# Summing SiLU's two channel chunks on POOL, with one power for two blocks, in a graph and feed-forward kernel

## The chip, the cores and the metric

One core of one Trainium2 chip. The kernel is a single launch, and the metric is the device time of that launch in microseconds (us). The engines are PE (matrix products and transposes), DVE (vector), ACT (scalar functions), POOL (GpSimd) and SP, which issues transfers here. Each engine runs its instructions in the order in which the kernel lists them, and they wait for each other by semaphores.

## The reference

The input is 3125 nodes of 256 channels and 50,000 weighted edges. A graph layer comes first: each node's normalized row is added up over its edges, multiplied by weights and added to the node. What the change touches is the second part, 30 steps on each row:

```python
def step(h, _):
    h = h + 0.01 * jnp.tanh(h)
    h = h * jax.nn.sigmoid(h)
    h = _layernorm(h, ln_w, ln_b)      # mean and variance over the 256 channels, eps 1e-5
    h = jnp.einsum('bsc,dc->bsd', h, W) + b
    return (h, None)
...
x = x + _L0_ffn_ref(_layernorm(x, axis=-1)[None], L0_ffn_ln_w, L0_ffn_ln_b, L0_ffn_W, L0_ffn_b)[0]
```

The mean's product with W is folded into the weights ahead of time. A step therefore needs only the factor (variance + eps) to the power -1/2, and the variance is the mean of squares minus the square of the mean.

## The kernel before

The 3125 rows are cut into 28 tiles of 112, and four tiles make a block of 448 columns; there are 7 blocks (NG = 7). In the feed-forward part the channels lie on the partitions, in two chunks of 128 (KC = 2), so a block is 128 x 2 x 448 numbers. Step k of block g is number q = 7k + g, and every engine goes through the same list of slots q = 0 to 216. The middle 196 slots are a hardware loop of 14 iterations with 14 slots each. A function called with a lag b works in slot q on block q - b. A block is needed again 7 slots later.

What each engine does in a slot:

- PE: the product of chunk 0, then chunk 1 (`chunk`, six f16 matmuls of 448 columns each: the weights are split into a high and a low part, the data too). Then `column_sums` of block q-1: 16 f32 matmuls with SiLU and 16 with its squares, each into 32 output partitions. Then `spread_factors` of block q-3: four transposes that put the factor of each row into every partition. Last `sums_to_rows` of block q-1: the sums, which ACT has copied out of PSUM, are transposed so that rows lie on partitions. In the last 7 slots `last_rows` stands in place of `chunk`.
- ACT: tanh of chunk 0, the square of the means of block q-2, tanh of chunk 1, the copy `evict_sums` of block q-1, SiLU of both chunks, the squares of both in one instruction.
- DVE: the sum h + 0.01 tanh(h) of each chunk (`sum_u`), the variance of block q-2 between them, then two scalings of block q-4 by the spread factors (`normalize` in f32, `high_part` in f16).
- POOL: the power -1/2 of block q-2 on 112 x 4 numbers (`rstd_of`), then `low_part` of block q-4, the difference of the two scalings. In the first 7 slots it also adds a bias to the residual (`bias_residual`).

Small tensors `vstep` and `rstep` hold two blocks each; waits keep a block from overwriting one still in use. The profile names tiles by the memory they lie in: `gath` stands for tanh sums, squares and low part, `numT` for SiLU's result, `iota_f` for the high part, `work` for the normalized data.

Of the kernel before, what the change touches and what calls it, by code (L numbers as in the profile page):

```python
# [31 lines left out]
ALU = mybir.AluOpType  # L32
# [4 lines left out]
def gnn_ffn_kernel(nc, x, src, dst, edge_weight, w_self, w_neigh, gnn_bias, ln_w, ln_b, w_ffn, b_ffn, out):  # L37
# [34 lines left out]
    with ExitStack() as ctx:  # L72
        def sb(name, shape, dt=F32):
            return ctx.enter_context(nc.sbuf_tensor(name, shape, dt))

        def sem(name):
            return ctx.enter_context(nc.semaphore(name))
# [53 lines left out]
        zero_col = sb("zero_col", [128, 1])  # L131
        sums = sb("sums", [128, 2, P])
        mean2 = sb("mean2", [P, 2, GT])
        vstep = sb("vstep", [P, 2, GT])
        rstep = sb("rstep", [P, 2, GT])
        lnb_mat = sb("lnb_mat", [128, KC, P])
        st = sb("st", [P, NT, 6])
        mv = sb("mv", [P, NT, 2])
# [71 lines left out]
        s_tanh = [sem(f"tanh_chunk_{c}_ready") for c in range(KC)]  # L210
        s_u = [sem(f"u_chunk_{c}_ready") for c in range(KC)]
        s_silu = [sem(f"silu_chunk_{c}_ready") for c in range(KC)]
        s_sq = sem("squares_ready")
        s_sum2 = sem("column_sums_ready")
        s_sume = sem("column_sums_evicted")
# [54 lines left out]
        def lagged(q, d):  # L270

            return not isinstance(q, int) or 0 <= q - d < K_LAST

        def wait_block(eng, s, q, d):

            if not isinstance(q, int) or q - d >= 0:
                eng.wait_ge(s, q - d + 1 if isinstance(q, int) else q + (1 - d))  # L277
# [49 lines left out]
        def _(pool):  # L327
# [5 lines left out]
            nc.gpsimd.iota(iota_f[:], pattern=[[1, SPAN]], base=0, channel_multiplier=0,  # L333
                           allow_small_or_imprecise_dtypes=True).then_inc(s_cst, 1)
            nc.gpsimd.memset(mhalf[:], -0.5).then_inc(s_cst, 1)
            nc.gpsimd.memset(numT[:], 0.0).then_inc(s_num, 1)

            pool.wait_ge(s_ln1w, 16 * NG)
# [25 lines left out]
                nc.gpsimd.tensor_tensor(x_sb[:, rows_of(g), :], x_sb[:, rows_of(g), :],  # L364
                                        bff_bc[:, :].unsqueeze(1).broadcast_to([P, GT, C]), ALU.add).then_inc(s_xb, 1)

            def rstd_of(q, b, r):

                wait_block(pool, s_v, q, b)
                wait_block(pool, s_fac, q, b + 2)  # L370
                nc.gpsimd.tensor_tensor(rstep[:, r, :], vstep[:, r, :], mhalf[:, :], ALU.pow).then_inc(s_rs, 1)  # L371

            def low_part(q, b, g):
                wait_block(pool, s_hn, q, b)
                wait_block(pool, s_hi, q, b)
                nc.gpsimd.tensor_tensor(loT[:, g, :, :], hnT[:, g, :, :], hiT[:, g, :, :], ALU.subtract).then_inc(s_lo, 1)  # L376

            def slot(q, i):
                if isinstance(q, int) and q < NG:
                    bias_residual(q)  # L380
                if lagged(q, 2):
                    rstd_of(q, 2, (i - 2) % 2)
                if lagged(q, 4):
                    low_part(q, 4, (i - 4) % NG)

            pool.wait_ge(s_cst, 3)
            ffn_slots(slot, pool, layer_step)

        @block.scalar
        def _(act):  # L390
# [79 lines left out]
            def square_means(q, b, r):  # L470
                wait_block(act, s_sumT, q, b)
                wait_block(act, s_v, q, b + 2)
                nc.scalar.activation(mean2[:, r, :], psV.rearrange("p (j m) -> p j m", j=GT)[:, :, 0],
                                     ACT.Square).then_inc(s_m2, 1)

            def slot(q, i):
                live = lagged(q, 0)
                if live:
                    tanh_chunk(q, i, 0)
                if lagged(q, 2):  # L480
                    square_means(q, 2, (i - 2) % 2)
                if live:
                    tanh_chunk(q, i, 1)
                if lagged(q, 1):
                    evict_sums(q, 1, (i - 1) % 2)
                if live:
                    silu_chunk(q, i, 0)
                    silu_chunk(q, i, 1)
                    square_rows(q, i)

            ffn_slots(slot, act, layer_step)
# [2 lines left out]
        def _(dve):  # L494
# [145 lines left out]
                                        bias_bc[:, :], ALU.add).then_inc(s_selfe, 1)  # L640

            dve.wait_ge(s_pad, 6)
            dve.wait_ge(s_cst, 3)
            make_onehot(onehot[:, 0, :, :], 0, None, s_oh)
            for first, end, tiles in RUNS:
                with dve.Fori(first, end) as i:
# [87 lines left out]
            def normalize(q, b, r, g):  # L734
                wait_block(dve, s_fac, q, b)
                nc.vector.tensor_tensor(hnT[:, g, :, :], sT[:, g, :, :], factors(r), ALU.mult).then_inc(s_hn, 1)  # L736
# [1 line left out]
            def high_part(q, b, r, g):  # L738
                nc.vector.tensor_tensor(hiT[:, g, :, :], sT[:, g, :, :], factors(r), ALU.mult).then_inc(s_hi, 1)  # L739

            def variance(q, b, r):
                wait_block(dve, s_m2, q, b)
                wait_block(dve, s_rs, q, b + 2)
                nc.vector.scalar_tensor_tensor(out=vstep[:, r, :],  # L744
                                               in0=psV.rearrange("p (j m) -> p j m", j=GT)[:, :, 16],
                                               scalar=LN_EPS, in1=mean2[:, r, :], op0=ALU.add, op1=ALU.subtract).then_inc(s_v, 1)

# [7 lines left out]
            def slot(q, i):  # L755
                live = lagged(q, 0)
                if live:
                    sum_u(q, i, 0)
                else:
                    result(q - K_LAST, 0)  # L760
                if lagged(q, 2):
                    variance(q, 2, (i - 2) % 2)
                if live:
                    sum_u(q, i, 1)
                else:
                    result(q - K_LAST, 1)
                if lagged(q, 4):
                    normalize(q, 4, (i - 4) % 2, (i - 4) % NG)
                if lagged(q, 4):
                    high_part(q, 4, (i - 4) % 2, (i - 4) % NG)  # L770

# [3 lines left out]
        def _(pe):  # L775
# [43 lines left out]
            mm.then_inc(s_bff, 1)  # L819

            pe.wait_ge(s_fold, FOLDED + 2)
            pe.wait_ge(s_cst, 3)
            extra = pe.alloc_register("tensor_extra_windows")
            entry = [pe.alloc_register(f"tensor_entry_{n}") for n in range(2 * RG)]
            pe.reg_mov(extra, 0)
# [98 lines left out]

            def column_sums(q, b, r, g):

                wait_block(pe, s_sq, q, b)
                wait_block(pe, s_sume, q, b + 1)
                parts = [(src, row, c) for src, row in ((sT[:, g, :, :], 0), (sqT[:, r, :, :], 1)) for c in range(KC)]
                for n, (src, row, c) in enumerate(parts):  # L930
                    for j in range(GT):
                        mm = nc.tensor.matmul(psS[32 * j:32 * j + 32, :], ones_c[:, row, :], src[:, c, j * P:(j + 1) * P],  # L932
                                              start=(n == 0), stop=(n == len(parts) - 1), tile_position=(0, 32 * j))
                mm.then_inc(s_sum2, 1)

# [2 lines left out]
                wait_block(pe, s_v, q, b + 1)  # L938
                transpose(psV, sums[:, r, :], 128).then_inc(s_sumT, 1)

            def spread_factors(q, b, r):

                wait_block(pe, s_rs, q, b)
                wait_block(pe, s_hi, q, b + 2)
                for j in range(GT):
                    mm = transpose(psF[:, r, j * P:(j + 1) * P], rstep[:, r, j:j + 1].broadcast_to([P, 128]), P)
                mm.then_inc(s_fac, 1)

            def main(q, i, d):
# [6 lines left out]

            def slot(q, i):
                main(q, i, 0)
                main(q, i, 1)
                if lagged(q, 1):  # L960
                    column_sums(q, 1, (i - 1) % 2, (i - 1) % NG)
                if lagged(q, 3):
                    spread_factors(q, 3, (i - 3) % 2)
                if lagged(q, 1):
                    sums_to_rows(q, 1, (i - 1) % 2)

# [25 lines left out]
```

## Time and profile before

| What | Value |
|---|---|
| median of 3 runs | 1438.18 us (1435.86 to 1439.11) |
| profiled execution, its own time | 1436.68 us |
| span of that execution | 1434.5 us |
| PE busy, share of the span | 1258.0 us, 88% |
| DVE busy | 989.5 us, 69% |
| ACT busy | 772.8 us, 54% |
| POOL busy | 1013.8 us, 71% |
| mean granted clock of PE | 0.843 |

The span is what the profiler sees between the first and the last instruction; the execution's own time holds 2.2 us more around it. Busy shares are means over two very different stages: the gathers of the graph layer up to about 560 us, and the 30 steps after that.

### The profile page before, as it was taken

The numbers are of one execution on the slowest core, as the hardware profiler recorded it, in microseconds if no ns is written. First come the engines' busy times: TensorE is split into PE (matmuls) and PEld (weight loads), VectorE is DVE, ScalarE is ACT, GpSimd is POOL, SyncE is SP. The second block draws the span as 40 slices with busy tenths as digits, with TensorE's granted clock in tenths as the row PEclk, the third lists the DMA queues.
The fourth block names the chain that finished last, engine by engine and source line by source line (L and its number), as shares of the span: only waits on it lengthen the run. The fifth ranks groups of instructions, "written<-read, shape, count | busy, mean of one in ns | idle before, by whom it ended". The sixth has DMA issues, their size and how long they took to land.

```text
span 1434.5 us, 35398 instructions
## 1 busy us (share of the span) xinstructions
PE 1258.0 (88%) x12322; PEld 905.8 (63%) x12323; DVE 989.5 (69%) x2058; ACT 772.8 (54%) x1648; POOL 1013.8 (71%) x850
## 2 busy tenths in 40 slices
PE   0788878887888787499999999999999999999998
PEld 0677777777777775356655656655656655656567
DVE  6443333333333337588888888888888888888887
ACT  4100000000000005788888888888888888888883
POOL 2677777777777763587777777777777777777775
PEclk9955555555555559799999999999999999999999
DMA  7433333333333330000000000000000000000003
GB/s 193 120 105 106 107 105 106 107 105 106 107 105 106 107 93 0 1 2 1 0 0 0 0 0 0 0 0 0 0 0 0 0 0 0 0 0 0 0 1 91
DMA packets 31072, 63.65 MB, mean 44 GB/s; under 512 B 7343, under 2 KB 18436, under 8 KB 30980
## 3 DMA queue, kind: packets, MB, share of 16 engines
q0 software_dynamic: 18816, 51.41, 12.5%
q1 hardware_dynamic: 11738, 10.96, 2.7%
q14 instruction: 77, 0.63, 0.1%
q10 hardware_dynamic: 426, 0.40, 0.1%
q8 instruction: 15, 0.25, 0.1%
HBM read 56.33 MB, written 6.41 MB: 44 GB/s over the span
## 4 chain that ended last, share of the span: by engine, by line
PE 56%; issue 1%; DVE 0%; POOL 0%; ACT 0%; POOLq 0%; ACTq 0%; DVEq 0%
PE ps L904 32%; PE ps L932 13%; PE ps L777 10%; PE ps L920 1%; POOL rstep L371 0%; DVE gath L727 0%; ACT gath L449 0%; POOL x_sb L364 0%; ACT numT L457 0%; DVE iota_f L739 0%; DVE work L736 0%; DVE x_sb L752 0%; DVE vstep L744 0%; ACT gath L463 0%; POOLq L277 0%
## 5 line engine op out<-in xcount | busy, mean ns | idle before, releaser
L376 POOL TENSOR_TENSOR gath<-work,iota_f 128x896 f16<-128x896 f32 x210 | 398.0, 1895 | 218.0 <-DVE iota_f L739 218.0
L345 POOL DMA_INDIRECT gath<-ln_scratch,idx x392 | 371.3, 947 | 150.9 <-issue 142.3
L832 PE MATMUL ps<-onehot,gath 128*128 128x64 f32 x1568 | 343.3, 405 | 90.8 <-DVE onehot L627 55.4
L832 PEld LDWEIGHTS ps<-onehot,gath 128*128 128x128 f32 x1568 | 331.7, 315 | 111.7 <-DVE onehot L627 76.8
L904 PE MATMUL ps<-iota_f,w 128*128 128x448 f16 x1624 | 373.4, 352 | 4.5 <-POOL gath L376 4.5
L727 DVE SCALAR_TENSOR_TENSOR gath<-ps,b,gath 128x448 f32<-128x448 f32 x406 | 277.7, 684 | 99.0 <-ACT gath L449 85.7
L449 ACT ACTIVATE gath<-ps,bcol 128x448 f32<-128x448 f32 x406 | 254.6, 627 | 32.2 <-PE ps L904 10.0
L424 ACT COPY lnT<-ps 128x224 f32<-128x224 f32 x28 | 9.7, 346 | 458.2 <-PE ps L777 458.2
L904 PEld LDWEIGHTS ps<-iota_f,w 128*128 128x128 f16 x1624 | 155.5, 97 | 118.5 <-issue 6.7
L739 DVE TENSOR_TENSOR iota_f<-numT,ps 128x896 f16<-128x896 f32 x210 | 227.1, 1081 | 0.0
L736 DVE TENSOR_TENSOR work<-numT,ps 128x896 f32<-128x896 f32 x210 | 226.3, 1078 | 0.0
L457 ACT ACTIVATE numT<-gath 128x448 f32<-128x448 f32 x420 | 220.0, 574 | 0.6 <-DVE gath L727 0.2
L904 PE MATMUL ps<-gath,w 128*128 128x448 f16 x812 | 219.9, 352 | 0.0
L371 POOL TENSOR_TENSOR rstep<-vstep,mhalf 112x4 f32<-112x4 f32 x210 | 211.6, 1008 | 7.4 <-DVE vstep L744 7.4
L463 ACT ACTIVATE gath<-numT 128x896 f32<-128x896 f32 x210 | 199.5, 950 | 17.3 <-ACT numT L457 0.4
L633 DVE TENSOR_TENSOR numT<-numT,ps 128x128 f32 x196 | 56.4, 288 | 190.4 <-PE ps L832 190.3
L627 DVE TENSOR_SCALAR onehot<-iota_f,dstT,wT 128x64 f32<-128x64 f32 x394 | 108.5, 334 | 81.7 <-issue 70.1
L932 PE MATMUL ps<-numT,ones_c 128*32 128x112 f32 x3360 | 124.8, 266 | 19.7 <-ACT gath L463 19.7
L932 PEld LDWEIGHTS ps<-numT,ones_c 128*32 128x32 f32 x3360 | 73.8, 109 | 96.5 <-issue 75.4
L777 PE MATMUL ps<-ident,rstep 112*128 112x112 f32 x840 | 125.2, 271 | 2.2 <-POOL rstep L371 2.2
L904 PEld LDWEIGHTS ps<-gath,w 128*128 128x128 f16 x812 | 79.4, 98 | 74.2
L932 PE MATMUL ps<-gath,ones_c 128*32 128x112 f32 x3360 | 119.7, 260 | 0.0
(118 smaller groups left out, 868.5 us busy)
## 6 DMA issues: line engine op xcount, KB each, us to landing
gath<-ln_scratch,idx POOLq DMA_INDIRECT x392, 2.7
ln_scratch<-work SPq DMA_DIRECT2D x7, 448.0 KB, 5.8
x_sb<-in_x_dram SPq DMA_DIRECT2D x6, 448.0 KB, 11.5
out_dram<-x_sb SPq DMA_DIRECT2D x6, 448.0 KB
x_sb<-in_x_dram SPq DMA_DIRECT2D x1, 336.0 KB
out_dram<-x_sb SPq DMA_DIRECT2D x1, 336.0 KB
w_raw<-in_L_gnn_W_self_dram SPq DMA_DIRECT2D x1, 256.0 KB, 3.2
w_raw<-in_L_gnn_W_neigh_dram SPq DMA_DIRECT2D x1, 256.0 KB, 3.4
```

The costliest lines, as they stand in the source:

```text
L345: nc.gpsimd.indirect_dma_start(out=gath[:, r, :], out_offset=None, in_=ln1_dram[:, :], in_offset=bass.IndirectOffsetOnAxis(ap=idx[:, r:r + ...
L371: nc.gpsimd.tensor_tensor(rstep[:, r, :], vstep[:, r, :], mhalf[:, :], ALU.pow).then_inc(s_rs, 1)
L376: nc.gpsimd.tensor_tensor(loT[:, g, :, :], hnT[:, g, :, :], hiT[:, g, :, :], ALU.subtract).then_inc(s_lo, 1)
L449: nc.scalar.activation(uT[:, i % 2, c, :], psZ[:, (i % 2) * KC + c, 0:B], ACT.Tanh, bias=zero_col[:, 0:1] if first else bcol[:, c:c + 1], ...
L457: nc.scalar.activation(sT[:, i % NG, c, :], uT[:, i % 2, c, :], ACT.Silu, scale=1.0 / Y_SCALE).then_inc(s_silu[c], 1)
L727: nc.vector.scalar_tensor_tensor(out=uT[:, i % 2, c, :], in0=psZ[:, (i % 2) * KC + c, 0:B], scalar=zero_col[:, 0:1] if first else b100[:, ...
L736: nc.vector.tensor_tensor(hnT[:, g, :, :], sT[:, g, :, :], factors(r), ALU.mult).then_inc(s_hn, 1)
L739: nc.vector.tensor_tensor(hiT[:, g, :, :], sT[:, g, :, :], factors(r), ALU.mult).then_inc(s_hi, 1)
L777: return nc.tensor.transpose(o, i, ident[0:n, 0:n])
L832: mm = nc.tensor.matmul(psB[:, j % 2, c * W:(c + 1) * W], rows, onehot[:, j % 2, h, :], start=(h == 0), stop=(h == 1))
L904: mm = nc.tensor.matmul(psZ[:, (i % 2) * KC + d, 0:B], w16[:, wp, c, d * 128:(d + 1) * 128], (loT if part else hiT)[:, g, c, :], start=(n ...
L932: mm = nc.tensor.matmul(psS[32 * j:32 * j + 32, :], ones_c[:, row, :], src[:, c, j * P:(j + 1) * P], start=(n == 0), stop=(n == len(parts) ...
```

## The change

POOL adds the two channel chunks of SiLU into a new tensor `pairT` (128 x 448), in the slot after SiLU. The column sums on PE read `pairT` in place of the two chunks, 8 matmuls for the 16 of before; the 16 on the squares stay. POOL takes the power of two blocks in one instruction of 112 x 8 numbers, in every second slot; `vstep` and `rstep` become rings of 14 blocks, and the waits that guarded two buffers go. On ACT the square of the means moves from between the two tanh, with lag 2, to between SiLU and the squares, with lag 1. On DVE the variance moves from between the two sums, lag 2, to between the two scalings, lag 1. On PE the spreading of factors moves from behind the column sums, lag 3, to between the two chunks, lag 4. The low part goes from lag 4 to lag 5.

```diff
--- before.py
+++ after.py
@@ -131,8 +131,10 @@
         zero_col = sb("zero_col", [128, 1])
         sums = sb("sums", [128, 2, P])
         mean2 = sb("mean2", [P, 2, GT])
-        vstep = sb("vstep", [P, 2, GT])
-        rstep = sb("rstep", [P, 2, GT])
+        vstep = sb("vstep", [P, 2 * NG, GT])
+        rstep = sb("rstep", [P, 2 * NG, GT])
+        mhalf2 = sb("mhalf2", [P, 2, GT])
+        pairT = sb("pairT", [128, 2, B])
         lnb_mat = sb("lnb_mat", [128, KC, P])
         st = sb("st", [P, NT, 6])
         mv = sb("mv", [P, NT, 2])
@@ -210,6 +212,7 @@
         s_tanh = [sem(f"tanh_chunk_{c}_ready") for c in range(KC)]
         s_u = [sem(f"u_chunk_{c}_ready") for c in range(KC)]
         s_silu = [sem(f"silu_chunk_{c}_ready") for c in range(KC)]
+        s_pair = sem("chunk_pair_summed")
         s_sq = sem("squares_ready")
         s_sum2 = sem("column_sums_ready")
         s_sume = sem("column_sums_evicted")
@@ -333,6 +336,7 @@
             nc.gpsimd.iota(iota_f[:], pattern=[[1, SPAN]], base=0, channel_multiplier=0,
                            allow_small_or_imprecise_dtypes=True).then_inc(s_cst, 1)
             nc.gpsimd.memset(mhalf[:], -0.5).then_inc(s_cst, 1)
+            nc.gpsimd.memset(mhalf2[:], -0.5).then_inc(s_cst, 1)
             nc.gpsimd.memset(numT[:], 0.0).then_inc(s_num, 1)
 
             pool.wait_ge(s_ln1w, 16 * NG)
@@ -364,11 +368,16 @@
                 nc.gpsimd.tensor_tensor(x_sb[:, rows_of(g), :], x_sb[:, rows_of(g), :],
                                         bff_bc[:, :].unsqueeze(1).broadcast_to([P, GT, C]), ALU.add).then_inc(s_xb, 1)
 
-            def rstd_of(q, b, r):
+            def rstd_pair(q, b, e):
 
                 wait_block(pool, s_v, q, b)
-                wait_block(pool, s_fac, q, b + 2)
-                nc.gpsimd.tensor_tensor(rstep[:, r, :], vstep[:, r, :], mhalf[:, :], ALU.pow).then_inc(s_rs, 1)
+                nc.gpsimd.tensor_tensor(rstep[:, e:e + 2, :], vstep[:, e:e + 2, :], mhalf2[:, :, :], ALU.pow).then_inc(s_rs, 2)
+
+            def chunk_pair(q, b, r, g):
+                for c in range(KC):
+                    wait_block(pool, s_silu[c], q, b)
+                wait_block(pool, s_sum2, q, b + 2)
+                nc.gpsimd.tensor_tensor(pairT[:, r, :], sT[:, g, 0, :], sT[:, g, 1, :], ALU.add).then_inc(s_pair, 1)
 
             def low_part(q, b, g):
                 wait_block(pool, s_hn, q, b)
@@ -378,12 +387,14 @@
             def slot(q, i):
                 if isinstance(q, int) and q < NG:
                     bias_residual(q)
-                if lagged(q, 2):
-                    rstd_of(q, 2, (i - 2) % 2)
-                if lagged(q, 4):
-                    low_part(q, 4, (i - 4) % NG)
-
-            pool.wait_ge(s_cst, 3)
+                if lagged(q, 1):
+                    chunk_pair(q, 1, (i - 1) % 2, (i - 1) % NG)
+                if i % 2 and lagged(q, 2):
+                    rstd_pair(q, 2, (i - 3) % (2 * NG))
+                if lagged(q, 5):
+                    low_part(q, 5, (i - 5) % NG)
+
+            pool.wait_ge(s_cst, 4)
             ffn_slots(slot, pool, layer_step)
 
         @block.scalar
@@ -477,8 +488,6 @@
                 live = lagged(q, 0)
                 if live:
                     tanh_chunk(q, i, 0)
-                if lagged(q, 2):
-                    square_means(q, 2, (i - 2) % 2)
                 if live:
                     tanh_chunk(q, i, 1)
                 if lagged(q, 1):
@@ -486,6 +495,9 @@
                 if live:
                     silu_chunk(q, i, 0)
                     silu_chunk(q, i, 1)
+                if lagged(q, 1):
+                    square_means(q, 1, (i - 1) % 2)
+                if live:
                     square_rows(q, i)
 
             ffn_slots(slot, act, layer_step)
@@ -640,7 +652,7 @@
                                         bias_bc[:, :], ALU.add).then_inc(s_selfe, 1)
 
             dve.wait_ge(s_pad, 6)
-            dve.wait_ge(s_cst, 3)
+            dve.wait_ge(s_cst, 4)
             make_onehot(onehot[:, 0, :, :], 0, None, s_oh)
             for first, end, tiles in RUNS:
                 with dve.Fori(first, end) as i:
@@ -738,10 +750,9 @@
             def high_part(q, b, r, g):
                 nc.vector.tensor_tensor(hiT[:, g, :, :], sT[:, g, :, :], factors(r), ALU.mult).then_inc(s_hi, 1)
 
-            def variance(q, b, r):
+            def variance(q, b, r, e):
                 wait_block(dve, s_m2, q, b)
-                wait_block(dve, s_rs, q, b + 2)
-                nc.vector.scalar_tensor_tensor(out=vstep[:, r, :],
+                nc.vector.scalar_tensor_tensor(out=vstep[:, e, :],
                                                in0=psV.rearrange("p (j m) -> p j m", j=GT)[:, :, 16],
                                                scalar=LN_EPS, in1=mean2[:, r, :], op0=ALU.add, op1=ALU.subtract).then_inc(s_v, 1)
 
@@ -758,14 +769,14 @@
                     sum_u(q, i, 0)
                 else:
                     result(q - K_LAST, 0)
-                if lagged(q, 2):
-                    variance(q, 2, (i - 2) % 2)
                 if live:
                     sum_u(q, i, 1)
                 else:
                     result(q - K_LAST, 1)
                 if lagged(q, 4):
                     normalize(q, 4, (i - 4) % 2, (i - 4) % NG)
+                if lagged(q, 1):
+                    variance(q, 1, (i - 1) % 2, (i - 1) % (2 * NG))
                 if lagged(q, 4):
                     high_part(q, 4, (i - 4) % 2, (i - 4) % NG)
 
@@ -819,7 +830,7 @@
             mm.then_inc(s_bff, 1)
 
             pe.wait_ge(s_fold, FOLDED + 2)
-            pe.wait_ge(s_cst, 3)
+            pe.wait_ge(s_cst, 4)
             extra = pe.alloc_register("tensor_extra_windows")
             entry = [pe.alloc_register(f"tensor_entry_{n}") for n in range(2 * RG)]
             pe.reg_mov(extra, 0)
@@ -924,12 +935,13 @@
 
             def column_sums(q, b, r, g):
 
+                wait_block(pe, s_pair, q, b)
                 wait_block(pe, s_sq, q, b)
                 wait_block(pe, s_sume, q, b + 1)
-                parts = [(src, row, c) for src, row in ((sT[:, g, :, :], 0), (sqT[:, r, :, :], 1)) for c in range(KC)]
-                for n, (src, row, c) in enumerate(parts):
+                parts = [(pairT[:, r, :], 0), (sqT[:, r, 0, :], 1), (sqT[:, r, 1, :], 1)]
+                for n, (cols, row) in enumerate(parts):
                     for j in range(GT):
-                        mm = nc.tensor.matmul(psS[32 * j:32 * j + 32, :], ones_c[:, row, :], src[:, c, j * P:(j + 1) * P],
+                        mm = nc.tensor.matmul(psS[32 * j:32 * j + 32, :], ones_c[:, row, :], cols[:, j * P:(j + 1) * P],
                                               start=(n == 0), stop=(n == len(parts) - 1), tile_position=(0, 32 * j))
                 mm.then_inc(s_sum2, 1)
 
@@ -938,12 +950,12 @@
                 wait_block(pe, s_v, q, b + 1)
                 transpose(psV, sums[:, r, :], 128).then_inc(s_sumT, 1)
 
-            def spread_factors(q, b, r):
+            def spread_factors(q, b, r, e):
 
                 wait_block(pe, s_rs, q, b)
                 wait_block(pe, s_hi, q, b + 2)
                 for j in range(GT):
-                    mm = transpose(psF[:, r, j * P:(j + 1) * P], rstep[:, r, j:j + 1].broadcast_to([P, 128]), P)
+                    mm = transpose(psF[:, r, j * P:(j + 1) * P], rstep[:, e, j:j + 1].broadcast_to([P, 128]), P)
                 mm.then_inc(s_fac, 1)
 
             def main(q, i, d):
@@ -956,11 +968,11 @@
 
             def slot(q, i):
                 main(q, i, 0)
+                if lagged(q, 4):
+                    spread_factors(q, 4, (i - 4) % 2, (i - 4) % (2 * NG))
                 main(q, i, 1)
                 if lagged(q, 1):
                     column_sums(q, 1, (i - 1) % 2, (i - 1) % NG)
-                if lagged(q, 3):
-                    spread_factors(q, 3, (i - 3) % 2)
                 if lagged(q, 1):
                     sums_to_rows(q, 1, (i - 1) % 2)
```

## Rows read from the trace of the kernel before

**Rows 1.** Table by stage: start:end, length, busy us (instructions) by engine, clock, DMA

```profile
600.00:650.00 50.00, 43.42 (x611) 27.93 (x609) 39.67 (x61) 42.88 (x89) 40.46 (x27) 1.00 0.01 2
...
700.00:900.00 200.00, 198.64 (x2512) 120.32 (x2515) 175.19 (x256) 172.39 (x358) 146.13 (x103) 1.00 0.00 0
```

**Rows 2.** The same table, one turn of the 14-slot loop

```profile
998.25:1053.00 54.75, 54.41 (x688) 32.94 (x687) 47.99 (x71) 47.25 (x100) 40.02 (x29) 1.00 0.00 0
```

**Rows 3.** The chain that ended last, shares by engine

```profile
PE 56%; issue 1%; DVE 0%; POOL 0%; ACT 0%; POOLq 0%; ACTq 0%; DVEq 0%
```

**Rows 4.** PE's timeline, one slot: start us, us, engine, line, tiles, count

```profile
1002.98 0.92 PE L904 MATMUL ps<-iota_f,w 128*128 128x448 f16 x4
...
1004.11 0.92 PE L904 MATMUL ps<-iota_f,w 128*128 128x448 f16 x4
...
1004.87 0.54 PE L904 MATMUL ps<-gath,w 128*128 128x448 f16 x2
1005.34 0.59 PE L932 MATMUL ps<-numT,ones_c 128*32 128x112 f32 x16
1005.75 0.57 PE L932 MATMUL ps<-gath,ones_c 128*32 128x112 f32 x16
1005.85 0.47 PE L932 MATMUL ps<-gath,ones_c 128*32 128x112 f32 x12
1006.25 0.60 PE L777 MATMUL ps<-ident,rstep 112*128 112x112 f32 x4
1006.69 0.32 PE L777 MATMUL ps<-ident,sums 128*112 128x128 f32 x1
...
1006.85 0.92 PE L904 MATMUL ps<-iota_f,w 128*128 128x448 f16 x4
```

**Rows 5.** ACT's timeline, the same slot

```profile
1005.45 0.64 ACT L449 ACTIVATE gath<-ps,bcol 128x448 f32<-128x448 f32 x1 [0.15 <-PE ps L904]
...
1006.38 0.25 ACT L468 COPY sums<-ps 128x112 f32<-128x112 f32 x1 [0.30 <-PE ps L932]
1006.53 1.04 ACT L457 ACTIVATE numT<-gath 128x448 f32<-128x448 f32 x2
...
1007.66 0.95 ACT L463 ACTIVATE gath<-numT 128x896 f32<-128x896 f32 x1
```

**Rows 6.** Timeline of the second slot of all, where no factors are spread

```profile
598.83 0.25 ACT L468 COPY sums<-ps 128x112 f32<-128x112 f32 x1 [0.69 <-PE ps L932]
...
599.14 0.32 PE L777 MATMUL ps<-ident,sums 128*112 128x128 f32 x1 [0.38 <-ACT sums L468]
```

**Rows 7.** PE's timeline in the last slots

```profile
1415.88 0.55 PE L777 MATMUL ps<-ident,rstep 112*128 112x112 f32 x4
1416.27 0.60 PE L920 MATMUL ps<-w,iota_f 128*112 128x256 f16 x4
...
1418.91 0.57 PE L777 MATMUL ps<-ident,rstep 112*128 112x112 f32 x4
1419.32 0.60 PE L920 MATMUL ps<-w,iota_f 128*112 128x256 f16 x4
```

**Rows 8.** POOL's groups over the span: count, busy us, mean ns, idle before

```profile
L376 POOL TENSOR_TENSOR gath<-work,iota_f 128x896 f16<-128x896 f32 x210 | 398.0, 1895 | 218.0 <-DVE iota_f L739 218.0
...
L371 POOL TENSOR_TENSOR rstep<-vstep,mhalf 112x4 f32<-112x4 f32 x210 | 211.6, 1008 | 7.4 <-DVE vstep L744 7.4
L364 POOL TENSOR_TENSOR x_sb<-x_sb,bff_bc 112x1024 f32<-112x1024 f32 x7 | 16.4, 2349 | 0.0
...
L353 POOL TENSOR_SCALAR ssq<-ssq 112x4 f32<-112x4 f32 x7 | 1.9, 274 | 23.9 <-ACT work L430 23.9
```

**Rows 9.** POOL's timeline in the first slots

```profile
613.80 1.89 POOL L376 TENSOR_TENSOR gath<-work,iota_f 128x896 f16<-128x896 f32 x1
615.66 2.36 POOL L364 TENSOR_TENSOR x_sb<-x_sb,bff_bc 112x1024 f32<-112x1024 f32 x1
```

**Rows 10.** Waits from 700 to 1300 us, longest in total: us, times, longest

```profile
POOL gath L376 <- DVE iota_f L739: 162.0, 154, 1.5
```

## The prediction

> **What bounds the kernel now.** I read the table by stage first. The change touches nothing in the graph part but one tiny constant, so only the 30 feed-forward steps count. There PE is busy for 198.6 of 200 us at granted clock 1.00, while DVE, ACT and POOL have gaps of 25 us and more [rows 1]. One turn of the loop holds 14 slots and takes 54.75 us, 3.91 us a slot [rows 2]. The chain of waits agrees: it runs along PE, over the products (L904), the column sums (L932) and the transposes (L777) [rows 3]. So a slot is as long as what PE issues in order.
>
> The order in one slot, from PE's timeline [rows 4]: product of chunk 0 at 1002.98, chunk 1 at 1004.11, column sums at 1005.34, the four transposes that spread the factors at 1006.25, the transpose of the sums at 1006.69, the next slot's chunk 0 at 1006.85. That is 3.87 us; the loop's edge makes the mean 3.91.
>
> The reader should look hardest at the transpose of the sums. It reads what ACT copies out of the column sums' bank. The copy starts at 1006.38, 1.04 after the column sums begin, and the transpose 0.31 after the copy's start [rows 4, 5]. In the second slot of all there are no factors to spread yet, and the same transpose again starts 0.31 after the copy (598.83 to 599.14); there PE shows 0.38 us idle before it, released by ACT [rows 6]. So the round trip PE, ACT, PE is the limit, and the four transposes that now stand in it cost nothing: they fill a hole.
>
> **The change part by part.**
>
> *Column sums.* They issue 32 matmuls a slot, 16 on SiLU and 16 on its squares; the sum over chunks made on POOL leaves 8 of the first kind. The first 16 take 0.41 us start to start (1005.34 to 1005.75), four of the others 0.10 (1005.75 to 1005.85) [rows 4]: eight are 0.20 (bounds 0.19 and 0.21). The copy and the transpose move forward by the same amount. Minus 0.20 on PE's path.
>
> *Spreading the factors* moves from between column sums and sums' transpose to between the two chunks. Nothing takes its place in the hole: the transpose of the sums still waits for ACT, and chunk 0 of the next slot stands behind it on PE. So the hole stays, now idle, and the four transposes become an addition. Price: in the last slots of the trace they already stand straight between f16 products, and take 0.39 us (1415.88 to 1416.27) and 0.41 (1418.91 to 1419.32) from their start to the next product [rows 7]. I take 0.40, with 0.39 as the lower bound. Upper bound: where the column sums follow f16 products, they start 0.47 after the start of the last two products (1004.87 to 1005.34), where two in the stream take 0.38 (six from 1002.98 to 1004.11 take 1.13) [rows 4], a gap of 0.09; with that, and the 0.44 that the spreading takes today, 0.53.
>
> The Trainium skill, TensorE: Matmul & The Clock Gate, section "Step-by-step: what each phase is for", says that matmuls keep program order and only weight loads are pulled ahead. By it the first load hides under the product before and the price is the low one, 39 us over the slots below in place of 41; the tail's 0.39 agrees, the gap of 0.09 before the column sums does not.
>
> Sum: +0.40 - 0.20 = +0.20 us a slot, a new slot of 4.07 (chunk 1 at 1.53, column sums at 2.76, copy at 3.60, transpose at 3.91, next at 4.07).
>
> *POOL.* It gets an add of 448 columns a slot and, in every second slot, one power of 8 columns for two of 4. The add is in no row. By columns, 448 of 1024 of 2.35 us gives 1.03, half of the 896-column subtraction 0.95; if the cost did not shrink with the columns, 1.90 [rows 8]. I take 1.03, since 896 and 1024 columns scale nearly by columns. The power: 1.01 for 4 columns, where a max on the same 4 takes 0.27 [rows 8]. If the 0.74 above the max doubles, 8 columns take 1.75; bounds 1.01 (no growth) and 2.02 (two calls). I take 1.75: the max shows that little of the 1.01 is the call. The subtraction takes 1.86 start to start (613.80 to 615.66) [rows 9]. Two slots need 2 x (1.86 + 1.03) + 1.75 = 7.53 us of the 8.14 that PE takes: POOL does not bound.
>
> Order matters more than the sum. The add waits for the second SiLU, whose end is 1.19 after the copy's start (1006.38, then 1006.53 + 1.04) [rows 4, 5]: 0.72 into the next slot, and I give the signal 0.03. Behind the waiting add stand the power and the subtraction. With both in a slot, the following add is ready at 0.75 + 1.03 + 1.75 + 1.86 + 1.03 = 6.42, or 2.35 into its slot, where the column sums want it at 2.76: 0.41 spare. The spread's factors come at 3.53 in their slot and are wanted in the next.
>
> *ACT.* The square of the means, 4 columns, moves behind the second SiLU. It puts the squares back by at most the 0.25 that the copy of 112 columns takes: 3.60 + 1.28 + 0.25 + 0.95 = 6.08, that is 2.01 into a slot whose column sums start at 2.76 [rows 5]. Hidden. The copy stands behind tanh of chunk 1, which runs 1.34 to 1.98 after chunk 1's first product (1004.11, 1005.45 + 0.64) [rows 4, 5]: done at 3.51, copy wanted at 3.60. It fits by 0.09.
>
> *DVE.* Variance moves behind the normalization, where its input, the squared means, is there at 3.60 + 1.28 + 0.25 = 5.13 at the latest. Should it wait, the high part stands behind it, and behind that the low part on POOL, which is wanted two slots later; DVE works 47.99 of 54.75 us in a turn [rows 2], so it has 0.48 a slot to lose. Hidden. The rings of 14 and the waits dropped with them cost and give nothing: POOL's wait, the longest in total, stands before the subtraction and not before the power [rows 10]. The second constant is one memset of 8 columns among the loads of the start.
>
> *Edges.* In the first slots POOL also makes seven bias additions of 2.35, and there it runs from one instruction straight into the next [rows 8, 9]. Each add puts 1.03 there and pairing the powers takes 0.13 off, while one subtraction falls a slot later. I take +1 us (0 to 3).
>
> **Sum.** Slots 7 to 210, 204 of them: 204 x 0.20 = 41, and 1: 1436.7 + 42 = 1479 against the profiled execution's own time. The median of the runs is 1.5 above that execution: 1480.
>
> **Rivals.**
>
> *The spread moves for nothing, faster.* If the transpose of the sums could follow the column sums at once, the 0.44 would only change places and the saved matmuls would come out: per slot +0.40 - 0.44 - 0.20 = -0.24, 1389 us. The break-even is a transpose that starts 0.2 sooner after the last column sum than now. Against it: 0.31 from the copy's start in both places, of which 0.25 is the copy [rows 4 to 6]. Chance 0.06.
>
> *PE pays the change of mode.* The spread costs 0.53: +0.33 a slot, 1507. For it: the gap of 0.09 before the column sums. Against it: the tail. Chance 0.10.
>
> *POOL late.* From twice the add plus the power above 4.22 (3.81 and the 0.41 spare) the column sums wait for the add. With 1.2 and 2.02 that is 0.20 per two slots, 0.10 a slot more: 1500. At 1.90 and 2.02 POOL is the bound with 4.77 a slot: 1623. For it: the add is in no row. Against it: the nearest rows scale by columns. Chance 0.10.
>
> *No difference.* The hole could be partly filled, if something else now in PE's path shrank by the same 0.20. No row shows what. Chance 0.04.
>
> **How the numbers follow.** The forecast has 0.70, with its own range 1475 to 1486 from 0.39 and 0.41 for the price, 0.19 and 0.21 for the saving and 0 to 3 for the start. The range of 1470 to 1510 takes in the change of mode and a slightly late POOL, and leaves out the faster case, no difference and the far end of POOL. Slower by over 0.2% (about what a measurement of this kernel can tell from no change) 0.90, within it 0.04, faster 0.06.
>
> **What would show it.** Each step of the forecast can be read in the new trace. PE: 24 column sums, an idle piece of about 0.37 before the transpose of the sums released by ACT's copy, the spread taking 0.40 between the chunks, 4.07 a slot, PE less busy than now. POOL: add about 1.0, power of 8 about 1.75, and no wait of the column sums on the add. Granted clock 1.00 still; from 600 to 650 us, where PE idled 6.6 of 50, it was 1.00 too [rows 1]. The prediction is wrong if the transpose of the sums does not wait, if the column sums wait for POOL, or if the copy waits behind tanh.

## The result and the profile after

The changed kernel takes 1482.97 us (median of 5 runs, 1481.14 to 1483.61) where the kernel before takes 1438.18: a ratio of 1.0308 with a 95% interval of 1.0297 to 1.0319. That is 44.8 us more; 42 had been forecast. The profiled execution took 1481.14 us, its span 1479.3.

The table by stage first: start, length, busy us by engine (PE, PEld, DVE, ACT, POOL), granted clock, DMA.

```profile
600.00:650.00 50.00, 39.77 (x435) 25.39 (x434) 34.73 (x53) 37.24 (x78) 45.28 (x29) 0.88 0.01 1
700.00:900.00 200.00, 180.49 (x2004) 107.18 (x2003) 167.07 (x244) 165.62 (x344) 184.07 (x123) 1.00 0.00 0
```

PE was busy 198.6 of 200 us in the loop before [rows 1] and is busy 180.5 now. So PE now waits for something for which it did not wait before. POOL went up to 92% (184.1 of 200 us), but it is not the limit yet, as its own timeline below shows. The waits from 700 to 1300 us say which wait it is (us in total, times, longest):

```profile
PEld ps L788 <- ACT sums L479: 90.3, 146, 0.7
...
PE ps L788 <- ACT sums L479: 55.2, 146, 0.4
PEld ps L944 <- issue: 30.7, 83, 0.4
PEld ps L944 <- POOL pairT L380: 23.3, 63, 0.4
```

PE waits for ACT's copy once in each of 146 slots, 55.2 / 146 = 0.38 us. No such line stood in the list of before. The chain of waits over two slots shows the same round trip, PE to ACT and back, where before it stayed on PE [rows 3]:

```profile
1000.64 0.76 PE ps L944 x24
1001.40 0.02 issue
1001.42 0.26 ACT sums L479
1001.68 0.04 issue
1001.73 0.32 PE ps L788
1002.05 1.14 PE ps L915 x6
1003.18 0.38 PE ps L788 x4
1003.57 1.14 PE ps L915 x6
1004.71 0.76 PE ps L944 x24
```

Last, the timeline of one slot on PE, with ACT's copies and one tanh (`gath<-ps`), to be held against [rows 4]:

```profile
1001.42 0.25 ACT L479 COPY sums<-ps 128x112 f32<-128x112 f32 x1
...
1001.73 0.32 PE L788 MATMUL ps<-ident,sums 128*112 128x128 f32 x1 [0.37 <-ACT sums L479]
...
1001.89 0.92 PE L915 MATMUL ps<-iota_f,w 128*128 128x448 f16 x4
...
1003.02 0.55 PE L788 MATMUL ps<-ident,rstep 112*128 112x112 f32 x4
...
1003.41 0.92 PE L915 MATMUL ps<-iota_f,w 128*128 128x448 f16 x4
...
1004.16 0.54 PE L915 MATMUL ps<-gath,w 128*128 128x448 f16 x2
...
1004.64 0.40 PE L944 MATMUL ps<-pairT,ones_c 128*32 128x112 f32 x8
1004.74 0.64 ACT L460 ACTIVATE gath<-ps,bcol 128x448 f32<-128x448 f32 x1 [0.55 <-PE ps L915]
...
1005.49 0.25 ACT L479 COPY sums<-ps 128x112 f32<-128x112 f32 x1
...
1005.95 0.92 PE L915 MATMUL ps<-iota_f,w 128*128 128x448 f16 x4
```

From 1001.89 to 1005.95 is a slot of 4.06 us, against 3.87. The spreading stands between the chunks and costs 1003.41 - 1003.02 = 0.39. The copy starts 0.85 after the column sums begin (1004.64 to 1005.49) where it was 1.04 [rows 4, 5]: 0.19 saved. The transpose still starts 0.31 after the copy.

The column sums do not wait for POOL beyond what they always take: they start 0.48 after the last two products (1004.16 to 1004.64), as they did before (0.47) [rows 4]. The list above names POOL for 63 of these starts because its add had ended last; the idle time is the same as in the 83 starts put down to "issue" (23.3 / 63 and 30.7 / 83, both 0.37).

POOL in the same two slots:

```profile
999.80 1.65 POOL L374 TENSOR_TENSOR rstep<-vstep,mhalf 112x8 f32<-112x8 f32 x1
...
1001.42 1.90 POOL L385 TENSOR_TENSOR gath<-work,iota_f 128x896 f16<-128x896 f32 x1
...
1003.27 1.14 POOL L380 TENSOR_TENSOR pairT<-numT 128x448 f32<-128x448 f32 x1
...
1004.37 1.90 POOL L385 TENSOR_TENSOR gath<-work,iota_f 128x896 f16<-128x896 f32 x1
...
1006.84 1.14 POOL L380 TENSOR_TENSOR pairT<-numT 128x448 f32<-128x448 f32 x1 [0.57 <-ACT numT L468]
```

From start to start the add takes 1.10 us, the power of 8 columns 1.62, the subtraction 1.85, and there is 0.57 us to spare before the second add: two slots hold 2 x (1.85 + 1.10) + 1.62 = 7.52 us of work, in 8.12.

The first and the last of the 210 transposes of the sums give the whole account. Here is one row of each kernel, before first (columns: count, shortest, median and longest ns, first and last start in us).

```profile
L777 PE MATMUL ps<-ident,sums x210: 274/321/461, 595.1 to 1413.1; 128*112 128x128 f32 x105
```

```profile
L788 PE MATMUL ps<-ident,sums x210: 320/322/462, 595.1 to 1457.5; 128*112 128x128 f32 x105
```

The stage starts at the same moment and is 44.4 us longer between these two starts; the end adds 0.4. The eighth transpose starts at 623.37 before and at 628.45 now, so 5.1 us are lost in the first seven slots, and the other 39.3 over the 202 that follow, 0.195 each (means, with the longer slot at the loop's edge in both kernels).

The first slots are a matter of their own:

```profile
613.05 2.34 POOL L368 TENSOR_TENSOR x_sb<-x_sb,bff_bc 112x1024 f32<-112x1024 f32 x1
615.36 1.13 POOL L380 TENSOR_TENSOR pairT<-numT 128x448 f32<-128x448 f32 x1
...
616.54 0.60 PE L944 MATMUL ps<-pairT,ones_c 128*32 128x112 f32 x8 [4.23 <-POOL pairT L380]
```

PE waits 4.23 us for one add that stands behind a bias addition on POOL. The table by stage for those 10 us, in which PE was busy 5.02:

```profile
610.00:620.00 10.00, 5.02 (x62) 3.17 (x55) 6.24 (x10) 5.71 (x13) 8.96 (x6) 0.77 0.01 2
```

The granted clock is 0.77 there, a mixture of the 1.2 and the 2.4 GHz level, where it was 1.00 before; the matmuls behind that wait run at the lower level (the next four f16 products take 1.65 us, in the steady slots 0.92).

This wait is not the whole of the 5.1. The slot that holds it is 2.7 us longer than before (7.43 for 4.71) and the one behind it 0.9. The second to the fourth slot together are 1.3 us longer; there the granted clock was 0.74 already (600 to 610 us), and 1.00 before. These traces do not show how much of the 1.3 is the clock.

### The profile page after: what moved, and what is told of

It is laid out like the page before. It is cut to its first block, busy times and chain, and to the rows that moved or that the text cites. A ratio compares the mean times of both kernels' runs of the same rounds, so it can differ in the third digit from the quotient of the medians.

```text
span 1479.3 us, 32128 instructions
## 1 busy us (share of the span) xinstructions
PE 1222.1 (83%) x10642; PEld 874.9 (59%) x10643; DVE 989.9 (67%) x2058; ACT 776.9 (53%) x1648; POOL 1207.8 (82%) x956
## 4 chain that ended last, share of the span: by engine, by line
PE 50%; ACT 4%; POOL 3%; issue 1%; POOLq 0%; DVE 0%; ACTq 0%
PE ps L915 29%; PE ps L944 10%; PE ps L788 9%; ACT sums L479 3%; POOL gath L385 2%; PE ps L931 1%; ACT numT L468 1%; POOL pairT L380 1%; POOL x_sb L368 0%; POOLq L267 0%; DVE x_sb L763 0%; ACTq L280 0%; POOLq L280 0%
## 5 line engine op out<-in xcount | busy, mean ns | idle before, releaser
L380 POOL TENSOR_TENSOR pairT<-numT 128x448 f32<-128x448 f32 x210 | 239.4, 1140 | 68.0 <-ACT numT L468 67.0
L468 ACT ACTIVATE numT<-gath 128x448 f32<-128x448 f32 x420 | 224.9, 579 | 0.2 <-DVE gath L739 0.2
L374 POOL TENSOR_TENSOR rstep<-vstep,mhalf 112x8 f32<-112x8 f32 x105 | 173.2, 1649 | 0.8 <-DVE vstep L755 0.8
L788 PE MATMUL ps<-ident,sums 128*112 128x128 f32 x210 | 68.1, 324 | 79.3 <-ACT sums L479 79.3
L788 PEld LDWEIGHTS ps<-ident,rstep 112*128 112x128 f32 x840 | 98.6, 137 | 29.4 <-DVE iota_f L751 0.2
```

The costliest lines, as they stand in the source:

```text
L380: nc.gpsimd.tensor_tensor(pairT[:, r, :], sT[:, g, 0, :], sT[:, g, 1, :], ALU.add).then_inc(s_pair, 1)
L468: nc.scalar.activation(sT[:, i % NG, c, :], uT[:, i % 2, c, :], ACT.Silu, scale=1.0 / Y_SCALE).then_inc(s_silu[c], 1)
L788: return nc.tensor.transpose(o, i, ident[0:n, 0:n])
```

## The experiments

Each edit below is against the kernel named in its heading; times are medians of the timed runs, ratios are to the kernel before on the same chip.

**The change with the spreading put back behind the column sums** (lag 4 stays).

```diff
                 main(q, i, 0)
-                if lagged(q, 4):
-                    spread_factors(q, 4, (i - 4) % 2, (i - 4) % (2 * NG))
                 main(q, i, 1)
                 if lagged(q, 1):
                     column_sums(q, 1, (i - 1) % 2, (i - 1) % NG)
+                if lagged(q, 4):
+                    spread_factors(q, 4, (i - 4) % 2, (i - 4) % (2 * NG))
```

> Changed kernel with one edit: the spreading of factors goes back behind the column sums, still with lag 4. Theory of the hole (the transpose of the sums waits 0.37 us for ACT's copy, and chunk 0 of the next slot behind it): the idle 0.37 before the transpose is filled again, the slot loses the 0.39 of the spreading, and PE alone would need 3.67 us. Then POOL's order sets the pace: add 1.10, power 1.62, subtraction 1.85 from start to start in an odd slot put the next add 4.57 after the first; the column sums of the even slot wait about 0.4 us for it; about 3.9 us a slot, 1445 to 1455 us in all. Rival (the new wait on POOL's add, or the moved variance and squared means, cost the time): undoing the place of the spreading changes little, 1475 us or more.

Measured: 1454.15 us, ratio 1.011 [1.0093, 1.0127]. One line of order is worth 29 us. PE's timeline, two slots:

```profile
1001.22 0.40 PE L944 MATMUL ps<-pairT,ones_c 128*32 128x112 f32 x8 [0.51 <-POOL pairT L380]
...
1002.53 0.92 PE L915 MATMUL ps<-iota_f,w 128*128 128x448 f16 x4
...
1004.90 0.40 PE L944 MATMUL ps<-pairT,ones_c 128*32 128x112 f32 x8
...
1006.21 0.92 PE L915 MATMUL ps<-iota_f,w 128*128 128x448 f16 x4
```

The slot from 1002.53 to 1006.21 takes 3.68 us, as PE's order alone was worked out. In every other slot the column sums wait for the add, and those slots take 4.25; the mean is 3.96. So the hole was the loss in the changed kernel, and with it filled POOL's order becomes the next limit: the add stands behind a power and a subtraction. That is why this kernel is still 1.1% slower than the one before, though its column sums are shorter. The wait costs 0.57 in those slots, a little more than the 0.4 expected.

**The kernel before with the spreading moved alone.**

```diff
                 main(q, i, 0)
+                if lagged(q, 4):
+                    spread_factors(q, 4, (i - 4) % 2)
                 main(q, i, 1)
                 if lagged(q, 1):
                     column_sums(q, 1, (i - 1) % 2, (i - 1) % NG)
-                if lagged(q, 3):
-                    spread_factors(q, 3, (i - 3) % 2)
```

> Kernel before with one edit: the spreading of factors moves between the two chunks, with lag 4; no add on POOL, 32 column sums, powers one by one. Theory of the hole: 0.39 us a slot for the four transposes, nothing comes back since the transpose of the sums still waits 0.37 for the copy; 4.26 us a slot, 204 slots, 1438 + 80 = 1518 us. Rival (the spreading is a neutral move and the loss comes from POOL's add): 1438 to 1445 us.

Measured: 1515.52 us, ratio 1.0535 [1.0517, 1.0552]. The slot takes 4.25 us, and the wait is the same:

```profile
1001.01 0.32 PE L777 MATMUL ps<-ident,sums 128*112 128x128 f32 x1 [0.37 <-ACT sums L468]
...
1004.32 0.57 PE L932 MATMUL ps<-gath,ones_c 128*32 128x112 f32 x16
1005.26 0.32 PE L777 MATMUL ps<-ident,sums 128*112 128x128 f32 x1 [0.37 <-ACT sums L468]
```

No add is on POOL here, so the rival that blames it falls. The move costs 0.38 a slot by itself (4.25 less 3.87). The transpose of the sums starts 0.94 after the sums of the squares (1004.32 to 1005.26) with nothing between them, and it did so with the four transposes between them (1005.75 to 1006.69) [rows 4]: in their old place they cost nothing. The changed kernel's 4.06 lies 0.19 below 4.25, and that is the saving of the shorter column sums.

**That kernel with the transpose of the sums a slot later**, so that nothing on PE waits for the copy.

```diff
                 main(q, i, 0)
+                if lagged(q, 2):
+                    sums_to_rows(q, 2, (i - 2) % 2)
                 if lagged(q, 4):
                     spread_factors(q, 4, (i - 4) % 2)
                 main(q, i, 1)
                 if lagged(q, 1):
                     column_sums(q, 1, (i - 1) % 2, (i - 1) % NG)
-                if lagged(q, 1):
-                    sums_to_rows(q, 1, (i - 1) % 2)
```

> The kernel with only the spreading moved (1515.5 us), with one edit more: the transpose of the sums goes out of its place behind the column sums and comes a slot later, between the next block's chunks ahead of the spreading, so that nothing on PE waits for ACT's copy. Theory (the idle 0.37 us in front of the transpose is the whole price of the move): the slot falls from 4.25 back to about 3.87, 1436 to 1446 us. Rival (the transposes between f16 products cost by themselves, the hole is only where it shows): 1490 us or more.

Measured: 1410.2 us, ratio 0.9794 [0.9778, 0.9811], 105 us less than its parent and about 2% less than the kernel before. Both theories missed it: the better one gave 1436 us at the least.

```profile
1001.59 0.27 PE L777 MATMUL ps<-ident,sums 128*112 128x128 f32 x1
1001.70 0.55 PE L777 MATMUL ps<-ident,rstep 112*128 112x112 f32 x4
1002.08 0.92 PE L904 MATMUL ps<-iota_f,w 128*128 128x448 f16 x4
...
1005.37 0.27 PE L777 MATMUL ps<-ident,sums 128*112 128x128 f32 x1
```

The five transposes take 1002.08 - 1001.59 = 0.49 between f16 products, where they took 1006.85 - 1006.25 = 0.60 behind the column sums [rows 4]. That 0.60 was set by the round trip, since the fifth started 0.31 after the copy even then [rows 4, 5]; deferring it gains not only the idle 0.37 but also this 0.11, which the filled hole still cost. The slot is 3.78 (1001.59 to 1005.37). The loop's edge, which made the mean slot 3.91 where most took 3.87, adds nothing here: (1387.4 - 596.1) / 209 is 3.786 (first and last transpose of the sums). So the spreading between the chunks is no worse a place; it was the empty hole behind it. Why the edge costs nothing in this order was not tried, and neither was the add on POOL together with this order.

**The change with early bias additions**: three in slot 0, one each behind the add of slots 1 to 4.

```diff
-                if isinstance(q, int) and q < NG:
-                    bias_residual(q)
+                for g in (range(3) if isinstance(q, int) and q == 0 else ()):
+                    bias_residual(g)
...
                     rstd_pair(q, 2, (i - 3) % (2 * NG))
+                if isinstance(q, int) and 1 <= q <= 4:
+                    bias_residual(q + 2)
```

> Changed kernel with one edit: the seven bias additions on POOL go three into slot 0 and one each behind the add of slots 1 to 4, so that none stands in slots 5 and 6. Theory: the 4.85 us that slots 1 to 7 took longer than before came from PE waiting 4.2 us for one add queued behind a bias addition, and from the lower granted clock behind that wait; most of it returns, 3 to 5 us, 1478 to 1480 us. Rival (POOL has too much work there in any order): under 1 us returns, 1482 us or more.

Measured: 1478.22 us, ratio 1.0272 [1.0255, 1.0289], 4.8 us less. In its profile the first seven slots take 29.9 us for 33.4. The longest distance there between two transposes of the sums is 5.04 us (604.82 to 609.86), where it was 7.43 (610.83 to 618.26).

**The change without the bias additions**, which leaves that part of the result out.

```diff
-                if isinstance(q, int) and q < NG:
-                    bias_residual(q)
```

> Changed kernel with the seven bias additions to the residual left out, so that part of the result is missing. It bounds what they cost beside the adds in the first slots. Theory (POOL's work in slots 4 to 6 is the start's loss, and the lower granted clock follows from PE's waits): the first seven slots fall from 33.4 to about 27 us, 1476 to 1478 us in all. Rival (the start is slow for another reason, as the granted clock by itself): they stay above 30 us.

Measured: 1475.45 us (two runs), ratio 1.0247 [1.0227, 1.0268]. The first seven slots take 28.5, not 27: two slots of 4.57 and 6.07 remain. In the first of them PE still waits 1.94 us for an add on POOL, which starts only when the subtraction before it ends (608.84). The table by stage of this kernel shows the clock in the second:

```profile
600.00:610.00 10.00, 5.66 (x86) 4.54 (x84) 7.69 (x14) 9.46 (x20) 6.92 (x7) 1.00 0.01 2
610.00:620.00 10.00, 9.05 (x82) 5.15 (x82) 6.24 (x10) 6.20 (x13) 7.88 (x6) 0.83 0.00 0
```

After 10 us in which PE was busy 5.66, the clock falls to a mean of 0.83, and four f16 products take 1.59 us. The time, too, came out below the 1476 to 1478 expected. Both theories are right in part: POOL's queue, with the adds alone in it, still makes PE wait, and the clock has a part that these runs do not measure apart.

**The change with single powers**, 112 x 4 in each slot.

```diff
-                nc.gpsimd.tensor_tensor(rstep[:, e:e + 2, :], vstep[:, e:e + 2, :], mhalf2[:, :, :], ALU.pow).then_inc(s_rs, 2)
+                nc.gpsimd.tensor_tensor(rstep[:, e, :], vstep[:, e, :], mhalf[:, :], ALU.pow).then_inc(s_rs, 1)
...
-                if i % 2 and lagged(q, 2):
-                    rstd_pair(q, 2, (i - 3) % (2 * NG))
+                if lagged(q, 2):
+                    rstd_pair(q, 2, (i - 2) % (2 * NG))
```

> Changed kernel with the power again one block in each slot (112 x 4) in place of two in every second slot. Theory (POOL has time to spare in a slot of 4.06 us: add 1.10, power 0.99, subtraction 1.85 are 3.94): no difference, 1480 to 1486 us, and the pairing of the powers has no part in the result. Rival (POOL's order in the slot holds up the column sums): 1490 us or more.

Measured: 1482.39 us, ratio 1.0289 [1.0272, 1.0307]; slots of 4.06 again. The two intervals overlap, so these runs show no part of the pairing in the result.

**The kernel before with the variance's places alone.** The square of the means and the variance go where the change puts them, with lag 1.

```diff
-                if lagged(q, 2):
-                    square_means(q, 2, (i - 2) % 2)
...
                     silu_chunk(q, i, 1)
+                if lagged(q, 1):
+                    square_means(q, 1, (i - 1) % 2)
+                if live:
                     square_rows(q, i)
...
-                if lagged(q, 2):
-                    variance(q, 2, (i - 2) % 2)
...
                     normalize(q, 4, (i - 4) % 2, (i - 4) % NG)
+                if lagged(q, 1):
+                    variance(q, 1, (i - 1) % 2)
```

> Kernel before with one part of the change alone: the square of the means moves between SiLU and the squares on ACT, the variance between the two scalings on DVE, both with lag 1. Theory (both lie beside PE's work): no difference, 1435 to 1442 us. Rival (DVE's variance waits for the means and holds up the high part, or the squares come late for the column sums): 1445 us or more.

Measured: 1438.08 us, ratio 1.000 [0.9991, 1.001]. No difference.

**The kernel before with f16 squares**: another way to shorten the column sums, with no work for POOL.

```diff
-        sqT = gath_flat[:, 2 * KC * B:4 * KC * B].rearrange("p (r k n) -> p r k n", r=2, k=KC)
+        sqT = gath_flat[:, 2 * KC * B:4 * KC * B].bitcast(F16)[:, 0:2 * KC * B].rearrange("p (r k n) -> p r k n", r=2, k=KC)
...
+            nc.vector.tensor_copy(ones_h[:], ones_c[:, 1, :]).then_inc(s_pad, 1)
...
-                        mm = nc.tensor.matmul(psS[32 * j:32 * j + 32, :], ones_c[:, row, :], src[:, c, j * P:(j + 1) * P],
+                        mm = nc.tensor.matmul(psS[32 * j:32 * j + 32, :], ones_h[:, :] if row else ones_c[:, 0, :],
+                                              src[:, c, j * P:(j + 1) * P],
```

> Kernel before with one edit: the squares of SiLU are written as f16 and summed over the channels with f16 ones, 8 matmuls of one pass in place of 16; so the squares are rounded to f16 before they are summed. It shortens the column sums without any work for POOL and leaves the spreading in the hole. Theory: shorter column sums are worth what they are shorter, 0.41 to about 0.12 us, so 0.25 to 0.29 a slot, 1380 to 1387 us. Rival one: the change from f32 to f16 inside the column sums takes 0.1 to 0.2 back, 1400 to 1420 us. Rival two: with a slot under 3.7 us ACT and DVE, 3.4 us of work a slot each, set the pace, 1410 us or more.

Measured: 1375.02 us, ratio 0.9555 [0.9539, 0.9571], 5 us below the range of the theory; neither rival came.

```profile
1004.52 0.59 PE L936 MATMUL ps<-numT,ones_c 128*32 128x112 f32 x16
1004.93 0.28 PE L936 MATMUL ps<-gath,ones_h 128*32 128x112 f16 x8
1005.14 0.60 PE L780 MATMUL ps<-ident,rstep 112*128 112x112 f32 x4
1005.58 0.31 PE L780 MATMUL ps<-ident,sums 128*112 128x128 f32 x1
1005.72 0.92 PE L908 MATMUL ps<-iota_f,w 128*128 128x448 f16 x4
```

The squares' part takes 0.21 from its start to the spreading (1004.93 to 1005.14), where it took 0.50 (1005.75 to 1006.25) [rows 4], and the spreading and the transpose follow as before. The slot is 3.56, 0.31 less. Shorter column sums are worth all they save, with the hole filled as here or idle as in the changed kernel (0.19), because the copy moves forward with them.

**The same with early bias additions**, by the edit shown above.

> The kernel with f16 squares (1375.0 us) with the bias additions on POOL in slots 0 to 4, none in slots 5 and 6. The squares are rounded to f16 before they are summed. In slots 5 and 6 it took 5.08 and 4.85 us where the steady slot is 3.56. Theory (POOL's bias additions set the pace there): 1 to 3 us come back, 1372 to 1374 us. Rival (the clock of the first slots sets it): 1375 us or more.

Measured: 1372.26 us, ratio 0.9527 [0.9511, 0.9543]; the first seven slots take 25.4 us for 27.5. Here POOL has no adds at all and 2.1 us come back, so part of the 3.4 that the same edit brought back in the changed kernel (33.4 to 29.9) may be a cost that the kernel before had too.

**All of it**: f16 squares, early bias additions, and PE's order with the deferred transpose.

> The kernel with f16 squares and early bias additions (1372.3 us), with the order of PE from the deferred transpose: chunk 0, transpose of the sums of block q-2, spreading of block q-4, chunk 1, column sums of block q-1. The squares are rounded to f16 before they are summed. Theory: both gains are PE's issue time and add up; 3.78 us a slot less 0.28 for the shorter column sums, 3.50, and no extra at the loop's edge, 1345 to 1355 us. Rival (ACT, at 191.5 of 200 us busy with f16 squares alone, becomes the bound at about 3.5 to 3.6 us a slot): 1358 us or more.

Measured: 1359.43 us, ratio 0.9451 [0.9435, 0.9467], the fastest kernel here, but 4 us over what was expected and in the range of the rival (ACT, 1358 us or more). Its slots take 3.54 us, not 3.50. The list of waits from 700 to 1300 us names ACT's squares ahead of the column sums in 169 slots:

```profile
PEld ps L938 <- ACT gath L466: 69.2, 169, 0.4
```

and in the timeline the column sums start 0.52 after the last two products, not 0.47, and 0.05 after ACT's squares end (1001.80 + 0.95 = 1002.75):

```profile
1001.80 0.95 ACT L466 ACTIVATE gath<-numT 128x896 f16<-128x896 f32 x1
...
1002.28 0.54 PE L910 MATMUL ps<-gath,w 128*128 128x448 f16 x2
...
1002.80 0.59 PE L938 MATMUL ps<-numT,ones_c 128*32 128x112 f32 x16
```

That is the 0.04 to 0.05 a slot that was missed: in so short a slot the squares come last. ACT, busy 189.6 of 200 us here, is the engine on which PE now waits.

## Why the prediction was right, and where it was off

*The round trip of the copy, and the spreading as its filling.* Shown four ways: the changed kernel has the 0.37 us of idle time in every slot, the transpose comes 0.94 after the sums of the squares with the spreading between or without it, putting the spreading back takes 29 us off, and deferring the transpose that waits takes 105 us off the kernel with the spreading moved alone.

*The price of the spreading, 0.40.* Measured 0.39 in the changed kernel and 0.38 a slot with that edit alone. The upper bound of 0.53, a gap when PE goes from f16 products to f32 transposes, did not come: that gap stands before the column sums and not before the transposes. The Trainium skill's rule in TensorE: Matmul & The Clock Gate, section "Step-by-step: what each phase is for", that loads are pulled ahead, agrees with the transposes' 0.39 here; the column sums keep their gap of 0.09.

*The saving, 0.20.* Measured 0.19, from the copy's start and again from 4.25 less 4.06. So 204 x 0.20 = 41 us were forecast, and 0.195 a slot makes 39.3 over 202.

*POOL.* The add was too cheap (1.03 for a measured 1.10), the power too dear (1.75 for 1.62); the sum of 7.53 for two slots is 7.52 in the trace because the two cancel. The verdict that POOL is no bound in a slot of 4.07 holds, and the single powers confirm it. The spare time was thin: in a slot of 3.68 the column sums wait for the add.

*ACT and DVE hidden.* The variance's places alone make no difference. The copy does not wait behind tanh of chunk 1: tanh ends 0.11 ahead of it (1004.74 + 0.64 to 1005.49), where 0.09 was forecast.

*The edges.* This is the term that was mis-sized: 1 us (0 to 3) forecast, 5.1 measured in the first seven slots. The estimate counted POOL's added work and let most of it disappear; it did not follow one add through the queue. That add stands behind a bias addition, PE waits 4.23 us for it, and part of the time behind it runs at the lower level of the clock, where the prediction expected 1.00 throughout. The estimate also took POOL to run without a gap in the first slots; in the trace before it does so from 610.50 us on, as in [rows 9], and has gaps of 0.2 to 1.6 us ahead of that. Early bias additions bring back 3.4 us in those slots; how the rest divides between POOL's queue and the clock stays open. The forecast time still came within 3 us, because this term is small beside the 41 us of the slots.

The rival "faster" needed the transpose to start sooner after the column sums. It starts 0.30 to 0.33 after the copy in every order tried that keeps it there.

## What to carry to other kernels

Before moving work away from a place where it seems to cost time, look for a round trip to another engine that it fills: an instruction that starts a fixed time after someone else's copy, whatever stands before it, is the sign. Here, work saved ahead of such a round trip counted in full (0.19 and 0.31 us a slot), and work taken out of it saved nothing and was paid where it landed (0.38). What waits for the round trip can also be taken a slot later, which here was worth more than filling it (3.78 us a slot for 3.87).

## What the runs showed of the hardware

A power on POOL costs more with more columns even when tiny: 0.99 us for 112 x 4 and 1.62 for 112 x 8 from start to start, some 0.16 for each column more. An add of 128 x 448 takes 1.10 there, a bit more than its share by columns of the 2.35 that 112 x 1024 takes. Transposes in f32 follow f16 products on PE without a gap (five in 0.49 us), while the column sums, which write 32 partitions each, start 0.09 later behind such products than the stream would. Behind the column sums the five transposes take 0.60, but there the fifth waits for the copy, so these runs do not show a price of that order by itself. Eight f16 matmuls of 32 output partitions and 112 columns take the place of 16 f32 ones, as the profile counts them, and 0.29 us less.
